# Output in eight transfers, and a running sum that joins the residual one expert earlier

## What was changed

The last specialist (expert 7) now adds its part to x and not to y. Before it, when expert 6 of a half has been added to y, GpSimd adds y of that half to x (the join). The shared expert adds its down product to x. The addition of a whole batch on GpSimd is gone. Each half of x is then stored by a transfer of its own, eight in all, each issued when its half is final.

```diff
+        self.x_parts = {}
...
-    sem = chip.semaphores("e", "raised lowered normed lessened powered gap opened routed added returned")
+    sem = chip.semaphores("e", "raised lowered normed lessened powered gap opened routed added joined")
...
                         q.wait_ge(sem["added"], added(b, EXPERTS - 1, c))
-                        e.tensor_tensor(y[:, tiles(b, c), :], y[:, tiles(b, c), :], by_tile(banks[n]),
+                        e.tensor_tensor(x[:, tiles(b, c), :], x[:, tiles(b, c), :], by_tile(banks[n]),
                                         ALU.add).then_inc(emptied[n], 1)
+                        chip.x_parts[b, c] = emptied[n], use
...
                     q.wait_ge(sem["added"], added(b, expert, c) - 2)
-                    e.tensor_tensor(y[:, tiles(b, c), :], y[:, tiles(b, c), :], part[c][:, :, :],
-                                    ALU.add).then_inc(sem["added"], 1)
-                elif c == CHUNKS - 1:
-                    before, summed = slot["down", b, expert, 0]
-                    q.wait_ge(emptied[before], summed)
-                    e.tensor_tensor(x[:, batch(b), :], x[:, batch(b), :], y[:, batch(b), :],
-                                    ALU.add).then_inc(sem["returned"], 1)
-                    chip.x_ready[b] = (sem["returned"], b + 1)
+                    if expert == EXPERTS - 1:
+                        q.wait_ge(sem["joined"], CHUNKS * b + c + 1)
+                        e.tensor_tensor(x[:, tiles(b, c), :], x[:, tiles(b, c), :], part[c][:, :, :],
+                                        ALU.add).then_inc(sem["added"], 1)
+                    else:
+                        e.tensor_tensor(y[:, tiles(b, c), :], y[:, tiles(b, c), :], part[c][:, :, :],
+                                        ALU.add).then_inc(sem["added"], 1)
+                    if expert == EXPERTS - 2:
+                        q.wait_ge(sem["added"], added(b, expert, c))
+                        e.tensor_tensor(x[:, tiles(b, c), :], x[:, tiles(b, c), :], y[:, tiles(b, c), :],
+                                        ALU.add).then_inc(sem["joined"], 1)
...
+        to = out.rearrange("b (t p) d -> p (b t) d", p=P)
         for b in range(BATCH):
-            chip.sync.wait_ge(*chip.x_ready[b])
-        nc.sync.dma_start(out.rearrange("b (t p) d -> p (b t) d", p=P), chip.x[:, :, :]).then_inc(stored, 16)
-        chip.sync.wait_ge(stored, 16)
+            for c in range(CHUNKS):
+                tiles = slice(TILES * b + TPB * c, TILES * b + TPB * (c + 1))
+                chip.sync.wait_ge(*chip.x_parts.get((b, c), chip.x_ready[b]))
+                nc.sync.dma_start(to[:, tiles, :], chip.x[:, tiles, :]).then_inc(stored, 16)
+        chip.sync.wait_ge(stored, 16 * BATCH * CHUNKS)
```

## The computation

```python
def _swiglu(x, w1, w2, w3):
    return jax.nn.silu(x @ w1.T) * (x @ w3.T) @ w2.T
...
X = X + out
nx = _rmsnorm(X, g2)
xf = nx.reshape(-1, d)
logits = xf @ Wr.T + expert_bias
rw = jax.nn.softmax(logits, axis=-1)
topw, topi = jax.lax.top_k(rw, TOP_K)
topw = jax.nn.softmax(topw, axis=-1)
combine = jnp.sum(jax.nn.one_hot(topi, NUM_EXPERTS, dtype=xf.dtype) * topw[..., None], axis=1)
shared = _swiglu(xf, sW1, sW2, sW3)
h = jax.nn.silu(jnp.einsum('td,efd->etf', xf, eW1)) * jnp.einsum('td,efd->etf', xf, eW3)
eo = jnp.einsum('etf,edf->etd', h, eW2)
specialist = jnp.einsum('te,etd->td', combine, eo)
moe_out = (shared + specialist).reshape(B, S, d)
return X + moe_out
...
x = x + _L1_ffn_ref(_layernorm(x, axis=-1), ...)
```

## Where the time went without the edit

| | before |
| --- | --- |
| time, median of 3 runs | 4979.39 us (4978.24 to 4981.22) |
| the profiled execution's own time | 4986.63 us |
| its span | 4985.3 us |
| PE / DVE / ACT / POOL busy | 4644.1 / 4342.9 / 3292.8 / 2934.6 us |
| mean granted clock of TensorE | 0.968 |
| written to HBM | 4.19 MB |

### Its profile

One profiled execution on the slowest core, in us unless ns is written; L12 is line 12 of the kernel. 1 busy time (PEld: TensorE's weight loads), 2 busy tenths in 40 slices (PEclk: granted clock), 3 DMA queues, 4 the chain that ended last, 5 costly groups with the idle time before them and its releaser, 6 DMA issues. The chain is left out here.

```text
span 4985.3 us, 146062 instructions
## 1 busy us (share of the span) xinstructions
PE 4644.1 (93%) x60680; PEld 3190.1 (64%) x60680; DVE 4342.9 (87%) x9142; ACT 3292.8 (66%) x6496; POOL 2934.6 (59%) x3105
## 2 busy tenths in 40 slices
PE   6999997999999999999999999999996999989988
PEld 3444444777777777777777777777775454545567
DVE  7989997999999999999999999999995788858666
ACT  4888884666666666666666666666663677756643
POOL 1330304878877887788778877887773222006654
PEclk7999997999999999999999999999997899979999
DMA  0000100000000000000000000000000000000000
GB/s 25 2 1 2 34 6 25 23 11 12 13 27 11 12 14 27 11 12 13 27 11 12 13 27 11 12 14 11 11 10 27 2 2 2 2 17 1 1 1 18
DMA packets 51752, 63.49 MB, mean 13 GB/s; under 512 B 12820, under 2 KB 41258, under 8 KB 50322
## 3 DMA queue, kind: packets, MB, share of 16 engines
q1 hardware_dynamic: 51090, 54.14, 3.7%
HBM read 25.17 MB, written 4.19 MB: 6 GB/s over the span
## 5 line engine op out<-in xcount | busy, mean ns | idle before, releaser
L1655 POOL TENSOR_TENSOR x<-x,b_cross 128x512 f32<-128x512 f32 x768 | 986.4, 1288 | 58.6 <-DVE b_cross L1502 58.6
L1661 POOL TENSOR_TENSOR x<-x,b_norm 128x512 f32<-128x512 f32 x768 | 789.6, 1049 | 203.3 <-ACT b_norm L1342 201.6
L1263 PE MATMUL psum<-b_w_vo,b_mixed 128*128 128x128 f32 x6144 | 778.7, 275 | 0.3 <-issue 0.3
L1263 PEld LDWEIGHTS psum<-b_w_vo,b_mixed 128*128 128x128 f32 x6144 | 753.1, 192 | 26.8 <-issue 0.4
L734 DVE TENSOR_REDUCE a_top<-psum 128x2 f32<-128x1024 f32 x512 | 603.6, 1216 | 64.9 <-PE psum L544 61.2
L658 ACT ACTIVATE a_prob<-psum 128x512 f32<-128x512 f32 x1024 | 543.2, 598 | 59.7 <-PE psum L561 46.1
L1668 POOL TENSOR_TENSOR x<-x,b_stat 128x512 f32<-128x512 f32 x384 | 398.2, 1051 | 305.9 <-DVE b_stat L1546 305.7
L1335 ACT ACTIVATE b_square<-psum 128x512 f32<-128x512 f32 x768 | 462.4, 602 | 143.6 <-PE psum L1186 121.1
L1384 ACT COPY b_mixed<-psum 128x512 f32<-128x512 f32 x768 | 439.5, 600 | 132.9 <-PE psum L1248 132.8
L1498 DVE TENSOR_TENSOR x<-psum,b_table 128x512 f32<-128x512 f32 x768 | 514.1, 669 | 14.2 <-ACT b_square L1335 13.6
L1502 DVE TENSOR_TENSOR b_cross<-psum,b_table 128x512 f32<-128x512 f32 x768 | 520.0, 677 | 0.0
(11 more groups left out here) (362 smaller groups left out, 10723.4 us busy)
## 6 DMA issues: line engine op xcount, KB each, us to landing
b_prev<-b_xs_x SPq DMA_DIRECT2D x24, 384.0 KB
ab<-in_L_ffn_Wqkv SPq DMA_DIRECT2D x6, 1024.0 KB, 5.2
b_shifted_x<-y SPq DMA_DIRECT2D x24, 224.0 KB
b_shifted_f<-y SPq DMA_DIRECT2D x48, 112.0 KB, 2.1
ab<-in_L_ffn_Wqkv SPq DMA_DIRECT2D x6, 512.0 KB, 6.1
ab<-in_L_ffn_Wo SPq DMA_DIRECT2D x6, 512.0 KB, 7.4
b_prev<-b_xs_x SPq DMA_DIRECT2D x24, 112.0 KB
x<-in_L_attn_x SPq DMA_DIRECT2D x4, 512.0 KB, 7.3
```

The costliest lines, as they stand in the source:

```text
L1263: made = e.matmul(banks[n][:, 0:D], mixed[:, h, :], w_vo[l % 2][:, h, :], start=h == 0, stop=h == 2 * PAIRS - 1)
L1655: e.tensor_tensor(turned, turned, crossing, ALU.add).then_inc(sem["roped"], 1)
L1661: e.tensor_tensor(rh, rh, bcast(norm[i % 2][:, 1, HPC * c:HPC * (c + 1)], 2, LDIM), ALU.mult).then_inc(sem["scaled"], 1)
```

## Expected

The mixture stage's serial tail (last VectorE sum, GpSimd addition, one whole-output transfer) ends the program: 4974.04 + 0.1 + 2.6 = 4976.7 against 4985.3 us, saving 8.6; 4979.4 - 8.6 = 4970.8 us, range 4967.5 to 4975.5.

## On the chip

About level: a run takes 0.17% less time than it did.

| | before | after |
| --- | --- | --- |
| median of 12 runs each | 4980.69 us | 4974.50 us |
| lowest to highest | 4971.72 to 4989.53 | 4965.35 to 4979.05 |
| span of the profiled execution | 4985.3 us | 4976.1 us |
| POOL busy, instructions | 2934.6 us, 3105 | 2934.9 us, 3109 |
| mean granted clock | 0.968 | 0.969 |

The ratio is 0.9983 with a 95% interval of 0.9975 to 0.9990, which is 5 to 12 us less. The predicted time was 4970.8 us, in a range of 4967.5 to 4975.5.

The account below looks back on a forecast made before the run.

Parts of the forecast that it names:

- The tail would shrink by 8.6 us: Program's end: the 2.34 us GpSimd addition and 0.14 before it go; the last transfer takes 2.6 us, not 8.7.
- Seven early transfers would be free: Mixture stage: the seven earlier output transfers fly beside work that asks nothing of the DMA engines, costing nothing.
- The joins would fit into GpSimd's idle time: Ahead of the tail: two 1.28 us joins per batch; two joined steps overrun 0.6 us, absorbed by 0.99 us idle.
- The old additions at the batch boundaries cost 0 to 0.5 us: Batch boundaries: nothing found waiting long for the old 2.34 us GpSimd addition; 0 to 0.5 us gain booked.
- The rival, joins that hold small VectorE operations of the next batch's routing and cost 7.7 us: Three boundaries: joins hold routing operations 1.28 us each; with further waits 4980 us; 0 to 1 us expected, slower 0.03.

## Looking back

### Why the prediction was right

The kernel got faster by 6.2 us (ratio 0.9983, interval 0.9975 to 0.9990), from a median of 4980.69 us to 4974.50. The main cause is the tail, what follows VectorE's last sum: the profile shows 11.26 us before and 2.34 us after, 8.9 us less. Of these, 2.5 us are GpSimd's addition of a whole batch and the step in front of it, and 6.4 us are the last transfer, 256 KB in place of 2048. Time and direction lay in the forecast, 4970.8 us in a range of 4967.5 to 4975.5, and the mechanism was the one forecast. The median came out 3.7 us above the forecast, which is within the scatter of the runs. Point by point (a join is GpSimd's new addition of one half of y to x, two a batch):

- **The tail would shrink by 8.6 us: right, 8.9.** The addition of y to x (2.34 us and the step before it) left the tail, and the transfer behind the last sum takes 2.3 us in place of 8.7. The estimate for it was 2.6 us, drawn through 112 KB at 2.1 us and 2048 KB at 8.7; the first of these was a copy of another kind. In the experts' stage run alone the change gained 9.5 us by medians (252.08 to 242.62). The store by itself gave 5.7 of them, and the new order of sums the other 3.7. That is more than the addition that left, for with the old sums two transfers had to wait for the whole batch and go out together (in the profiles of the kernel's second half, 3.3 us from there to the end in place of 2.3).
- **Seven early transfers would be free: right, within what the runs resolve.** In the kernel's second half run alone, with eight transfers and the old sums, the stage took 200.9 us up to its last sum; with one transfer it took 200.7. In the stage run alone it was 200.7 against 200.1.
- **The joins would fit into GpSimd's idle time: right, with little to spare.** The forecast had two joined steps overrun by 0.6 us and the 0.99 us of idle time in the next step take that up. With the change GpSimd runs five operations in a row and has 0.34 us of idle left before its last sum. With a second addition behind each join the stage alone took 5.6 us more, 248.18 us.
- **The old additions at the batch boundaries cost 0 to 0.5 us: right.** With the old sums kept in the first three batches and only the last joined early, the stage took 242.77 us against 242.62.
- **The rival, joins that hold small VectorE operations of the next batch's routing and cost 7.7 us: did not happen, but lies close.** In the profile after, at the last routing, the first join runs beside operations that it doesn't slow, and the second starts 0.11 us behind a small addition of the routing. When GpSimd's sums came 0.7 us later, for the second addition, VectorE's cast in the routing took 1.03 us in place of 0.28, three times. That made up 2.3 us of the stage's longer time, and GpSimd's longer queue at the end 2.5.
- **From the tail to the median.** The forecast took 8.6 us from a base of 4979.39, the median of the three runs then at hand, and gave 4970.8; over 12 runs the kernel before stands at 4980.69. The tail holds 8.9 us of gain and the medians show 6.2. No run found the difference ahead of the tail: from the opening of the experts' stage to its last sum it took 200.7 us before (4773.31 to 4974.04) and 200.8 after (4772.95 to 4973.76). A version with another tail, which took as long from the opening of the stage to the end (203.5 us against 203.2), gained 10.3 us by its medians. The intervals of the two gains, 5 to 12 and 5 to 15 us, both hold 8.9, so 6.2 and 10.3 are best read as two measurements of one effect, with runs of one kernel that spread over 12 to 18 us. Much of that spread arises ahead of the experts' stage: in the second half of the kernel alone, four versions with the same code up to the stage reached it at 959.8 to 965.5 us. Of the runs of that half before the change, the slowest had the lowest granted clock (1184.15 us at 0.926 against 1170.80 at 0.941); that the clock causes it was not tested. That the median of the whole kernel fell into a range 8 us wide, narrower than this spread, is in part luck; the tail's 8.9 us against a forecast of 8.6 is the firmer sign.

A tail shortened further, with the last specialist's product and sum fused on VectorE and a last transfer of 128 KB, brought nothing: the fused operations took 1.13 us for 0.69, and the last product waited 0.42 us for their PSUM bank. No run shows which of the two versions is faster.

### What to carry to other kernels

Read what follows the last computation as a part of its own: here the last 11.3 us of 4985 held an addition and a 2 MB store, one behind the other, with nothing beside them. Let each piece of the output leave when it is final, and order the sums so that the engine that finishes last writes the result itself. To judge a gain that is smaller than the scatter of the whole, run the stage alone, or measure in each profile from a common point to the end; and where work is moved onto an engine with idle time, ask which of the other engine's operations it will now run beside.

### What the runs showed of the hardware

- Stores from SBUF through SyncE's queue, 512 bytes a row, took 1.9 us for 128 KB, 2.3 for 256, 3.2 for 512 and 8.7 for 2048. Between 256 and 2048 KB that is 6.4 us for 1792 KB, 287 GB/s, with 1.4 us fixed. The Trainium skill, in DMA: Bandwidth & Descriptors, section Anatomy of one DMA, has for the GpSimd-issued path 2.0 us plus the bytes at 436 GB/s; its form, a fixed part and a rate, agrees, but its figures would give 6.8 us for 2048 KB, an estimate, and 8.7 were measured on this other path. The measured ones decide here.
- A VectorE cast of 128x64 took 0.20 us beside an idle GpSimd and 1.03 us when it came while a GpSimd sum was running, and the 128x64 addition with both operands in SBUF 0.22 and 1.04; `e_hid` and `e_part`, which read PSUM, took 0.67 to 0.69 us either way. The Trainium skill, in SBUF — State Buffer, section Who interferes with whom, says that a cast, if it runs in a mode that uses two ports, and a tensor_tensor with both inputs in SBUF contend with a GpSimd instruction that reads SBUF, and that whichever issues first makes the other wait to its end. By that rule the cast waits for the running sum, and the traces agree: in the run with the second addition the sum ended at 89.85 + 1.26 = 91.11 us, and the cast, begun at 90.13, at 91.16. With the change the sum ended at 90.44 us, and the cast, begun at 90.22, at 90.50. In which mode the cast ran no run shows.
